# A GRU and a Runge-Kutta scan on one core: three small operations moved in the last five steps

### What does this kernel compute?

```python
def cell(h, x):                               # GRU, 512 -> 3 * 512
    gi = x @ W_ih + b_ih
    gh = h @ W_hh + b_hh
    r = sigmoid(i_r + h_r)
    z = sigmoid(i_z + h_z)
    n = tanh(i_n + r * h_n)
    return (1.0 - z) * n + z * h
...
def _derivative(q, p, drive, coupling, bias):
    i_couple = tanh(q) @ coupling.T           # 512 x 512
    dq = q - q ** 3 / 3.0 - p + drive + i_couple + bias
    dp = EPSILON * (q + ALPHA - BETA * p)
    return (dq, dp)
# rk4: four derivatives per step, q and p clipped to +-20
...
x = x + gru_scan(cond, x)
x = x + rk4_scan(cond, cond, x)
```

### What was edited?

For steps 59 to 63 (those of index `LAST_STEPS` and later), three operations change their place. The first of b's sums and the low part of h go from VectorE to GpSimd, each as an addition or subtraction of a copy that ScalarE scales beforehand; the copies lie in a buffer that the input splits no longer use by then. The first sum is made from q and the kept part of b, where VectorE made it from the difference q - b, so the factor of the kept part changes with it. The n gate's sum (`cell_n_in`) stays on VectorE but is issued in stage 0, behind the product `cell_n_rh`, where it was issued behind stage 0's q.

```diff
+        LAST_STEPS = 1 + (LAST_PIECE - FIRST_PIECES) // 3
+        h_scaled, q_part = xs_scaled[:, 0, :], xs_scaled[:, 1, :]
+
+        def is_last(t):
+
+            return t >= LAST_STEPS
...
         # ScalarE
+            def scale_h(u):
+
+                act.wait_ge(xs_lo_ready, xs_count(T - 1))
+                act.wait_ge(h_lo_ready, u + 1)
+                nc.scalar.activation(h_scaled, h[:, :], ACT.Copy, scale=scale[:, MAG_COND:MAG_COND + 1]).then_inc(h_scaled_ready, 1)
+
+            def scale_q(t):
+
+                act.wait_ge(xs_lo_ready, xs_count(T - 1))
+                act.wait_ge(b_sum_ready, 3 * t)
+                nc.scalar.activation(q_part, q[:, 0, :], ACT.Copy, scale=B_STEP / 3).then_inc(q_part_ready, 1)
...
             def keep_b(t):
                 wait(act, b_ready, t)
-                nc.scalar.activation(b_kept[:, :], b_state[:, :], ACT.Copy, scale=1.0 - B_STEP / 3).then_inc(b_kept_ready, 1)
+                nc.scalar.activation(b_kept[:, :], b_state[:, :], ACT.Copy,
+                                     scale=1.0 - B_STEP / 3 * (2 if is_last(t) else 1)).then_inc(b_kept_ready, 1)
...
                 if t > 0 and more_gates:
                     seed_rz(t + 2)
+                if is_last(t) and more_cells:
+                    scale_q(t)
                 tanh(t, 1)
...
                 if more_cells:
                     split_h_hi(t + 1)
+                    if is_last(t):
+                        scale_h(t + 1)
...
         # VectorE
             def stage_b(t, s):
 
                 dve.wait_ge(e_seeded, 3 * t + s + 1)
-                if t < T - 1:
+                if t < T - 1 and not (is_last(t) and s == 0):
                     dve.wait_ge(b_sum_ready, 3 * t + s + 1)
...
-                if more_cells:
+                if more_cells and not is_last(t):
                     sum_b(t, 0)
                 if t > 0:
                     split_tanh_lo(t, 0)
...
                 if more_cells and t > 0:
                     cell_n_rh(t + 1)
+                if more_cells and is_last(t):
+                    cell_n_in(t + 1)
...
-                if more_cells:
+                if more_cells and not is_last(t):
                     cell_n_in(t + 1)
                 if t > 0:
                     stage_y(t, 1)
...
-                if more_cells:
+                if more_cells and not is_last(t):
                     split_h_lo(t + 1)
                 stage_q(t, 2)
...
         # GpSimd
+            def split_h_lo(u):
+                pool.wait_ge(h_hi_ready, u + 2)
+                pool.wait_ge(h_scaled_ready, u - LAST_STEPS)
+                subtract(h_lo[:, :], h_scaled, h_hi[:, :], h_lo_ready)
+
+            def start_b_sum(t):
+                pool.wait_ge(b_kept_ready, t + 1)
+                pool.wait_ge(q_part_ready, t - LAST_STEPS + 1)
+                add(b_sum[:, 0, :], q_part, b_kept[:, :], b_sum_ready)
...
                     add_out(t - 1)
+                if is_last(t) and more_cells:
+                    start_b_sum(t)
                 step_q(t)
...
                 if more_cells:
+                    if is_last(t):
+                        split_h_lo(t + 1)
                     pool.wait_ge(h_lo_ready, t + 3)
                     cell_drive(t + 1)
```

More of the change, by code:

```diff
@@ L221, in gru_rk4_kernel @@
         drive_ready = sem("drive_ready")
+        h_scaled_ready = sem("h_scaled_ready")
+        q_part_ready = sem("q_part_ready")
         e1_raw_ready = sem("e1_raw_ready")
```

### What did one profiled run look like?

One profiled execution on the slowest core, in us unless ns is written; L12 is line 12 of the kernel. 1 busy time (PEld: TensorE's weight loads), 2 busy tenths in 40 slices (PEclk: granted clock), 3 DMA queues, 4 the chain that ended last, 5 costly groups with the idle time before them and its releaser, 6 DMA issues.

```text
span 931.0 us, 55351 instructions
## 1 busy us (share of the span) xinstructions
PE 909.4 (98%) x23786; PEld 867.6 (93%) x23786; DVE 877.8 (94%) x2364; ACT 673.8 (72%) x1657; POOL 364.2 (39%) x506
## 2 busy tenths in 40 slices
PE   8999999999999999999999999999999999999787
PEld 6889999999999999999999999999999999999674
DVE  4999999999999999999999999999999999999997
ACT  3867777777777777777777777777777777766653
POOL 0034444443443443444444344344344334423431
PEclk9999999999999999999999999999999999999999
DMA  9201111101101101111110110111000000000000
GB/s 348 72 9 43 50 37 32 36 29 38 32 27 38 32 27 38 32 32 32 33 36 27 38 32 27 38 32 32 26 15 26 26 21 21 27 20 21 26 15 13
DMA packets 29331, 35.79 MB, mean 38 GB/s; under 512 B 3616, under 2 KB 27936, under 8 KB 28960
## 3 DMA queue, kind: packets, MB, share of 16 engines
q1 hardware_dynamic: 29088, 32.27, 10.8%
HBM read 23.87 MB, written 8.39 MB: 35 GB/s over the span
## 4 chain that ended last, share of the span: by engine, by line
PE 84%; DVE 8%; issue 3%; ACT 2%; DMA 1%; SPq 1%; POOL 0%; DVEq 0%; ACTq 0%
PE ps_rk L363 34%; PE ps_gi L411 24%; PE ps_rz L363 17%; PE ps_n L363 8%; DMA whh_raw<-whh_in 1%; DVE q L751 1%; DVE ps_own L797 1%; DVE ps_own L754 1%; DVE ps_rk L751 1%; DVE ps_own L751 1%; DVE wih_lo L751 1%; ACT ps_act L622 1%; ACT th_hi L626 1%; DVE b_sum L751 1%; DVE th_lo L751 1%
## 5 line engine op out<-in xcount | busy, mean ns | idle before, releaser
L622 ACT ACTIVATE ps_act<-q 128x256 f32<-128x256 f32 x193 | 74.9, 388 | 163.4 <-DVE q L751 156.4
L411 PE MATMUL ps_gi<-xs_hi,wih_hi 128*128 128x256 f16 x672 | 183.2, 273 | 0.0
L411 PE MATMUL ps_gi<-xs_hi,wih_lo 128*128 128x256 f16 x672 | 183.2, 273 | 0.0
L411 PE MATMUL ps_gi<-xs_lo,wih_hi 128*128 128x256 f16 x672 | 183.2, 273 | 0.0
L363 PE MATMUL ps_rk<-th_hi,cpl_lo 128*128 128x64 f16 x4096 | 161.3, 193 | 13.1 <-ACT th_hi L626 9.0
L363 PEld LDWEIGHTS ps_rk<-th_hi,cpl_lo 128*128 128x128 f16 x4096 | 143.8, 98 | 21.2 <-issue 17.6
L363 PE MATMUL ps_rk<-th_lo,cpl_hi 128*128 128x64 f16 x4096 | 161.4, 193 | 0.6 <-DVE th_lo L751 0.6
L363 PE MATMUL ps_rk<-th_hi,cpl_hi 128*128 128x64 f16 x4096 | 161.4, 193 | 0.0
L363 PEld LDWEIGHTS ps_rk<-th_lo,cpl_hi 128*128 128x128 f16 x4096 | 137.1, 98 | 0.9 <-DVE th_lo L751 0.7
L363 PEld LDWEIGHTS ps_rk<-th_hi,cpl_hi 128*128 128x128 f16 x4096 | 137.1, 98 | 0.0
L751 DVE SCALAR_TENSOR_TENSOR th_lo<-ps_act,th_hi 128x256 f16<-128x256 f32 x256 | 108.4, 423 | 19.7 <-ACT ps_act L632 18.4
(11 more groups left out here) (148 smaller groups left out, 2110.2 us busy)
## 6 DMA issues: line engine op xcount, KB each, us to landing
ring<-x_in SPq DMA_DIRECT2D x64, 128.0 KB, 2.3
out<-ring SPq DMA_DIRECT2D x64, 128.0 KB, 1.7
xs_raw<-x_in SPq DMA_DIRECT2D x60, 128.0 KB, 2.3
wih_raw<-wih_in SPq DMA_DIRECT2D x4, 768.0 KB, 7.9
whh_raw<-whh_in SPq DMA_DIRECT2D x4, 768.0 KB, 11.8
cpl_raw<-cpl_in SPq DMA_DIRECT2D x1, 1024.0 KB, 17.7
q<-cond_in SPq DMA_DIRECT2D x1, 128.0 KB, 5.8
h<-cond_in SPq DMA_DIRECT2D x1, 128.0 KB, 8.7
```

Source lines behind the costliest of these rows:

```text
L411: last = nc.tensor.matmul(ps.rearrange("p (j b) -> p j b", j=CHUNK), w[:, k, m * P:(m + 1) * P], v[:, :, k, :], start=(r == 0), stop=(r == ...
L622: nc.scalar.activation(th, q[:, s, :], ACT.Tanh).then_inc(th_ready, 1)
```

### How long did it take before?

| | us |
|---|---|
| median of 3 runs | 931.96 (931.85 to 932.99) |
| the profiled execution's own time | 932.79 |
| span of the profiled execution | 931.0 |
| PE busy | 909.4 (98%) |
| DVE busy | 877.8 (94%) |
| ACT busy | 673.8 (72%) |
| POOL busy | 364.2 (39%) |

### What was predicted before the run?

In its last five steps the kernel was taken as bound by a serial chain per Runge-Kutta stage through VectorE's in-order queue, ScalarE and TensorE. Three times about 0.43 and once 0.25 gave plus 1.6 on 931.96: 933.5 us, range 932.0 to 934.7.

### Did it help?

New time over old: 1.0031, so close to no change.

| | before | after |
|---|---|---|
| median, us | 931.96 (931.59 to 932.99, 9 runs) | 934.81 (933.41 to 938.82, 9 runs) |
| profiled execution: own time, us | 932.79 | 934.58 |
| profiled execution: span, us | 931.0 | 932.6 |

The ratio is 1.0031, with a 95% interval of 1.0022 to 1.0039: slower by 2.85 us, with an interval that leaves out 1. The forecast was 933.5 us with a range up to 934.7, so the direction was right and the range was missed by 0.1 us; being slower by over 0.2% had been given a chance of 0.38, less than the 0.55 for a change within 0.2%. Measured a second time, the same kernel had again a ratio of 1.0031.

The account below looks back on a forecast made before the run.

Parts of the forecast that it names:

- the three reasons given: Stages 0 and 1: removing b's sum buys nothing, n_in waits for the first n operation's result, n_in's old slot gains nothing.
- The third: Stage 0: ScalarE's gate tanh sets the first n operation's start, so removing b's sum ahead of it buys nothing.
- The gain in stage 2: Stage 2: without h's low part, q starts about 884.25 instead of 884.52, 0.27 us gained, only about 0.07 counted.
- these terms: Four steps with a next cell: three times about 0.43 us and once 0.25 us, given as plus 1.6 us.

### Why the direction was right and the size too small

**The main cause of the slowdown is the n gate's sum in stage 0, 2.0 us over four steps.** The prediction said that it would stand between two operations which VectorE runs without a gap, and put q back by roughly 0.5 us per step. Moved alone, it lengthened the four steps by 0.44 to 0.52 us each, 1.98 us in the trace with the clock's part taken off. With idle matmuls (whose results nobody reads) put into TensorE's pauses as well, it was 2.00 us in the trace, and the ratio was 1.0021 (1.0012 to 1.0030). Two of the three reasons given also held: the n sum waited for the first n operation's result (0.45 us from start to start), and in stage 1 the low part of tanh waited for ScalarE's square, so that the freed slot stayed empty. The third had the right outcome and the wrong wait. The prediction said that ScalarE's gate tanh sets the start of the first n operation, so that taking b's sum out ahead of it buys nothing. But in both traces that operation starts 0.39 us after VectorE's operation in front of it (876.67 to 877.06, now 877.09 to 877.48), the spacing that an operation of 0.48 us has elsewhere too, and 0.16 us after the gate's tanh ended. What b's sum freed was lost earlier: the low part of tanh in stage 0 waits for ScalarE's square as well, and VectorE now idles 0.42 us in front of it.

The Trainium skill's page "VectorE: DVE Perf Modes", in "The DRAIN you can't avoid", has an operation wait until the one before it has left the pipe, and one that is not held start earlier. The trace agrees with the second half: before, an operation that reads none of its result followed the first n operation after 0.33 us, while that one took 0.42.

**The gain in stage 2 was rightly found to be mostly given back, and was itself a little smaller.** The prediction expected 0.27 us in stage 2, with q starting 0.45 us after base, and 0.07 of it to survive, since 72 gate matmuls fill TensorE up to the next coupling. In the change, q did follow base, but after 0.53 us: 0.19 us were gained, of which 0.10 were left after stage 3. With the two moves to GpSimd alone, all four steps together were 0.27 us shorter, and the kernel took 931.96 us against 932.37, a ratio of 0.9996 (0.9987 to 1.0004): no difference that can be measured.

**The sum of these terms was right for the trace, and the step from it to the median failed.** The terms add up to 1.54 us, given as 1.6, and the steps show 1.51. That it is so close is partly luck, for two misses cancel: step 59 grew by 0.33 us instead of 0.43, and step 62 by 0.34 instead of 0.25. The prediction then added its sum to 931.96 as if nothing but order changed. It put the cost of TensorE's longer pauses and of TensorE's clock at nothing, without a reason. The longer stage 0 made the pause between the couplings of stages 0 and 1 1.95 us instead of 1.53 in steps 59 to 61. Of 17 executions of the change, 9 had a mean granted clock of 0.998 or less; of 39 executions of the kernel before whose clocks are known, one. In the second measurement of the change, the executions with a lowered clock had a median of 936.13 us and those without one of 934.24. Both traces of the change are of executions at full clock, so where the clock fell in it was not seen. Where a trace caught it, with the n sum moved alone, the clock stood at 0.50 for almost 7 us of step 59, and the two stages in it took 1.93 us longer; the mean clock of that execution was 0.996, as in several of the change. With idle matmuls filling the pauses of the change, and its steps equally long, no clock fell under 0.999, and it cost 1.52 us instead of 2.85 (ratio 1.0016, 1.0007 to 1.0025).

The Trainium skill's page "TensorE: Matmul & The Clock Gate", in "What's actually happening", says that a gate sets TensorE's clock by how busy the engine has been recently. The one trace with a fall agrees as far as it goes: full rate while the projections filled the pauses, half rate, 1.2 GHz, about 1 us after a pause of 1.95 us, and full rate again at 873.7 us, after TensorE had worked without a pause from 869.17 us on. The traced executions of the change had the same pauses and kept the full rate.

**What stays open.** In the first measurement the clock does not account for the whole rest. Its five executions of the change at full clock had a median of 934.58 us, which is inside the forecast range, but 2.6 us over the kernel before, where the steps explain 1.5; in the second measurement, three such executions were 1.15 us over. The scatter of the other parts of an execution, 1.4 to 2.1 us in the three sets of the kernel before, can hold that difference, but it was not traced. Whether the longer pause or the slightly thinner work as a whole brings the clock down was not tried apart, for the filling removes both. The trace with the fall speaks for the pause: a single one of 1.95 us, behind more than 700 us of almost unbroken work, stood before it. Why the same pause does it in one execution and not in another is not shown.

### What carries over to other kernels?

An operation moves for nothing only into a place where its engine waits. Before moving it, find on both sides the wait that ends last: here the slot that it left became empty time, and the slot that it took had none. A delay on another engine can also cost by way of TensorE's clock where it lengthens TensorE's pauses, in some executions and not in others; look at the clock of each execution, not only at the trace of one.

### What was not expected of the hardware?

With a pause of 1.95 us where there had been one of 1.53 us in TensorE's work, in three steps near the end, about half of the executions had clocks of 0.992 to 0.998, where the kernel before had them once in 39. The pause of 1.81 us between stages 1 and 2 stood in the kernel before as well. Against the median at full clock, a lowered clock went with 0.6 to 2.6 us more, and with about 4 us in the two worst executions, at 0.992 and 0.993. Six idle matmuls per pause, 1.46 us of TensorE's time, removed it almost wholly: 21 of 22 filled executions had a clock of 0.999 or more, and in the traces the steps were as long as without them.
